# VectorE's quantiser thresholds one step behind ScalarE's in attention, units from step 12, and none in the first stage's last two tiles

### What is the reference?

```python
def nf4_quant_dequant(w):                 # w1, w2: (2752, 1024), w3: (1024, 2752)
    flat = w.reshape(-1, 64)
    absmax = max(abs(flat), axis=1)
    normalized = flat / where(absmax == 0, 1, absmax)
    idx = searchsorted((CODE[:-1] + CODE[1:]) / 2, normalized)   # 15 thresholds
    return (CODE[idx] * absmax).reshape(w.shape)

# cross-attention: batch 2, 512 queries, 1024 keys, 32 query heads, 8 key heads, width 128
q, k, v = rope(layernorm(x) @ wq), rope(ctx @ wk), ctx @ wv
attn = softmax(q @ k.T / sqrt(128) + mask)
x = x + (attn @ v) @ wo
...
x = x + (silu(x @ dq(w1).T) * (x @ dq(w2).T)) @ dq(w3).T
```

### What was edited?

In attention VectorE works through step n - 1 of the plan in step n, while ScalarE keeps step n; the lag of GpSimd's part goes from 1 to 2. The thresholds begin at step 12, where they began at step 4; the first maximum moves from step 2 to step 9 and the first normalisation from before the loop to step 10. The loads of the first two units and of the mask's second half move from before SyncE's loop to its step 1, behind the load of the second head's queries. In the projections the last two of 128 tiles have weight 0 and so get no threshold.

```diff
@@ front_stage, weight
+            if n >= 126:
+                return 0.0
@@ attention_stage
+        UNITS_FROM = 12
-        plan = Spread(len(units), [n >= 4 for n in range(ALL - 4)], sync_lag=6)
+        plan = Spread(len(units), [n >= UNITS_FROM for n in range(ALL - 4)], lag=2, sync_lag=6)
@@ SyncE, do_step, after the fetches and stores of the step
+                if n == 1:
+                    for u in range(2):
+                        nf.load_early_sync(sp, u, u, units[u][0])
+                    sp.dma_start(mk[:, QT:], tiles[:, QT:]).then_inc(mask_in[QT], 16)
@@ SyncE, before the loop
-            for u in range(2):
-                nf.load_early_sync(sp, u, u, units[u][0])
-            sp.dma_start(mk[:, QT:], tiles[:, QT:]).then_inc(mask_in[QT], 16)
             program(sp, do_step)
@@ GpSimd, do_step
+                if n == UNITS_FROM - 2:
+                    nf.norm_gpsimd(pool, 0, 0)
@@ GpSimd, before the loop
-            nf.norm_gpsimd(pool, 0, 0)
             program(pool, do_step)
@@ VectorE, do_step
-                if n == 2:
+                if n == UNITS_FROM - 3:
                     nf.max_vector(dve, 0, 0, 0)
-                for u, j in planned(plan.steps, n):
+                for u, j in planned(plan.steps, n - 1):
                     nf.step_vector(dve, u, u % 2, [j], u // 2)
```

More of the change, by code:

```diff
@@ L959, in _ @@
         def _(sp):
+            tiles = mask.rearrange("b (t p) k -> p (b t) k", p=P)
             def fetch(kind, x):
@@ L1008, in _ @@
                 sp.sem_inc(inv_out[s], 64)
-            tiles = mask.rearrange("b (t p) k -> p (b t) k", p=P)
             for t in range(QT):
                 sp.dma_start(mk[:, t], tiles[:, t]).then_inc(mask_in[t], 16)
-            for u in range(2):
-                nf.load_early_sync(sp, u, u, units[u][0])
-            sp.dma_start(mk[:, QT:], tiles[:, QT:]).then_inc(mask_in[QT], 16)
             program(sp, do_step)
```

### Where does the old version spend its time?

How to read it: one execution, slowest core, us unless ns; L and a number is a source line. 1 busy time by engine, 2 the same in 40 slices (tenths; PEclk the granted TensorE clock), 3 DMA queues, 4 the chain that set the end, 5 groups by cost and what they waited for, 6 DMA issues and landing times. The chain is left out here.

```text
span 3254.1 us, 41680 instructions
## 1 busy us (share of the span) xinstructions
PE 2975.2 (91%) x14144; PEld 2385.9 (73%) x14144; DVE 2598.3 (80%) x3708; ACT 2113.4 (65%) x2759; POOL 1029.8 (32%) x615
## 2 busy tenths in 40 slices
PE   7999999997999999999997999976269999999999
PEld 6888888885787788788786676754137777777787
DVE  5899999985888887888885999995775888888753
ACT  4786777765788788778785788861414555555521
POOL 4636177883223322323321455520000111111100
PEclk9999999998999999999998999996579999999999
DMA  5455334433122122122124343310312212222211
GB/s 176 141 171 167 122 117 140 150 121 120 62 95 76 65 85 85 63 84 88 62 72 172 113 139 125 123 39 7 100 43 72 65 65 71 65 72 84 65 39 55
DMA packets 188441, 307.37 MB, mean 94 GB/s; under 512 B 15712, under 2 KB 102752, under 8 KB 188256
## 3 DMA queue, kind: packets, MB, share of 16 engines
q1 hardware_dynamic: 188256, 305.09, 28.5%
HBM read 216.57 MB, written 88.47 MB: 94 GB/s over the span
## 5 line engine op out<-in xcount | busy, mean ns | idle before, releaser
L213 ACT ACTIVATE fr_nf_above<-fr_nf_raw,sharp 128x1024 f32<-128x1024 f32 (+1 forms) x360 | 388.0, 1098 | 103.5 <-DVE fr_nf_val L228 95.3
L228 DVE SCALAR_TENSOR_TENSOR fr_nf_val<-fr_nf_above,fr_nf_val 128x1024 f32<-128x1024 f32 (+1 forms) x336 | 402.8, 1199 | 37.5 <-ACT fr_nf_above L213 12.6
L1087 ACT ACTIVATE at_pr<-at_sc,at_low 128x1024 f32<-128x1024 f32 x256 | 294.6, 1151 | 141.3 <-DVE at_low L1135 108.7
L213 ACT ACTIVATE ff_nf_above<-ff_nf_raw,sharp 128x1024 f32<-128x1024 f32 x255 | 291.7, 1148 | 95.3 <-DVE ff_nf_val L228 72.9
L1150 DVE TENSOR_TENSOR at_ptl<-at_t,at_pth 128x512 fp32r<-128x512 f32 x512 | 326.5, 679 | 10.9 <-ACT at_pth L1097 10.5
L1135 DVE CUSTOM_DVE_ANT_0 at_sc<-at_s,at_mk 128x1024 f32<-128x1024 f32 x256 | 311.8, 1218 | 19.7 <-issue 18.4
L228 DVE SCALAR_TENSOR_TENSOR ff_nf_val<-ff_nf_above,ff_nf_val 128x1024 f32<-128x1024 f32 x238 | 303.3, 1274 | 20.4 <-ACT ff_nf_above L213 18.6
L213 ACT ACTIVATE ou_nf_above<-ou_nf_raw,sharp 128x1024 f32<-128x1024 f32 x240 | 267.3, 1117 | 78.6 <-DVE ou_nf_val L228 66.6
L1097 ACT ACTIVATE at_pth<-at_t 128x512 fp32r<-128x512 f32 x512 | 278.9, 594 | 53.4 <-PE at_t L1196 50.1
L1196 PE MATMUL at_t<-ident,at_pr 128*128 128x128 f32 x2048 | 276.0, 277 | 36.4 <-DVE at_ptl L1150 36.1
L118 PE MATMUL fr_acc<-fr_xh,fr_wh 128*128 128x512 f32 x768 | 300.9, 392 | 7.2 <-POOL fr_wl L745 5.5
(11 more groups left out here) (197 smaller groups left out, 7264.8 us busy)
## 6 DMA issues: line engine op xcount, KB each, us to landing
ff_raw<-dq SPq DMA_DIRECT2D x63, 512.0 KB, 4.0
fr_raw<-in_L_xattn_wq SPq DMA_DIRECT2D x32, 512.0 KB, 4.5
q_d<-fr_res SPq DMA_DIRECT2D x64, 256.0 KB, 2.3
rows<-q_d SPq DMA_DIRECT2D x64, 256.0 KB, 2.7
at_inv_row<-r_d SPq DMA_DIRECT2D x64, 256.0 KB, 3.5
o_d<-at_ot SPq DMA_DIRECT2D x64, 256.0 KB, 2.0
ou_oraw<-o_d SPq DMA_DIRECT2D x32, 512.0 KB, 3.6
ou_wraw<-in_L_xattn_wo SPq DMA_DIRECT2D x32, 512.0 KB, 4.0
```

Of the source, the lines that this page charges most:

```text
L213: act.activation(self.above[:, (s + j) % 2, 0:width], self.raw[:, s, 0:width], ACT.Relu, bias=self.sharp[:, j:j + 1], scale=SHARP).then_in ...
L228: dve.scalar_tensor_tensor(v, above, STEPS[j], v, ALU.min, ALU.add).then_inc(self.stepped.sem, 1)
L1087: act.activation(pr[:, n % 2], sc[:, n % 2], ACT.Exp, bias=low[:, n % 2:n % 2 + 1], scale=-1.0, accum_out=sums[:, h % 2, quarter:quarter + ...
```

### How fast was the old version?

| What | Before |
| --- | --- |
| median of 3 runs | 3266.97 us (3261.55 to 3272.63) |
| the profiled execution's own time | 3255.93 us |
| its span in the profile | 3254.1 us |
| mean granted clock of TensorE | 0.962 |
| busy over the span: TensorE, VectorE, ScalarE, GpSimd | 91%, 80%, 65%, 32% |
| 0 to 745 us (projections): TensorE, VectorE busy | 724.57, 655.60 us |
| 745 to 830 us (end of projections, start of attention): the same | 60.12, 49.98 us, granted clock 0.82 |
| 830 to 1260 us (attention): the same | 415.15, 348.50 us, granted clock 1.00 |
| 1260 to 1720 us (attention): the same | 446.01, 372.88 us, granted clock 1.00 |

### Faster or slower?

The edit saved 1.5% of the run time.

| What | Before | After |
| --- | --- | --- |
| median | 3266.16 us, 4 runs (3261.55 to 3272.63) | 3215.86 us, 4 runs (3205.11 to 3221.28) |
| ratio, 95% interval | | 0.985 (0.9833 to 0.9867) |
| span of the profiled execution | 3254.1 us | 3214.7 us |
| first instruction of attention | 756.24 us | 759.80 us |
| masked reduction of step 0 / 12 / 255 starts | 764.11 / 814.00 / 1744.61 us | 767.68 / 804.10 / 1695.26 us |

The account below looks back on a forecast made before the run. The prediction took TensorE to bound attention's steady stretch. Its terms, 15 + 9 + 2.5 - 1 = 25.5 us, taken from 3267 us gave 3241 us, range 3228 to 3257.

Parts of the forecast that it names:

- the ceiling of the steady stretch: Attention, 830 to 1720 us: TensorE's idle time, some 29 us, is all that a better order can win.
- Half of it: Attention's steady stretch: about half of TensorE's idle time, 15 us, goes; the rest comes from crowded steps that keep their work.
- The start of attention: Steps 2 to 4: query load ahead of unit loads and large mask, GpSimd's normalisation out of the way; about 9 us saved.
- the price of the two steps: Start of attention: the two steps from 2 to 4 fall from 16.3 to 7.6 us, about 3.8 each as in the steady stretch.
- The end of the first stage: End of the projections: no units in the last two tiles, 2.5 us sooner, less 1 us for the moved thresholds.
- The tail term: End of the projections: without units in the last two tiles the stage closes about 2.5 us sooner.
- The price of the move: Projections: the five or so thresholds moved to other tiles cost VectorE time, say 1 us after hiding.
- The four accumulators: Projections: they mostly hide the VectorE time of the moved thresholds, leaving say 1 us.
- The way to the other side: Thresholds one in two steps delay the subtraction or first stage's fuller tiles, some 20 us; ends near 3275; slower 0.04.

### Why the time fell by twice the forecast

**The main cause.** In attention each engine works in program order. In about every second step VectorE had a quantiser threshold (1.22 us) to add that ScalarE computed only behind its exponential of the same step. VectorE waited 1.3 us for it on average, 138.3 us in 103 waits between 830 and 1700 us, and its next reduction, ScalarE's next exponential and TensorE's transposes came late. With the additions one step behind, that wait is gone, and the 243 steps from 12 to 255 took 891.2 us in place of 930.6; these 39.4 us are most of the gain. Moving VectorE's additions (and GpSimd's part of a unit) one step back, and nothing else, did as much (888.3 us, and 3220.9 us against 3261.6 for the whole kernel). Two steps of lag gave the same (891.4 us), and so did the kernel before with ScalarE's threshold moved ahead of its exponential (888.6 us), where VectorE's order was left alone. A reduction behind a step in which VectorE added a threshold began 2.01 us after the start of its last score product before, 0.86 with the change and 0.78 with the threshold ahead of the exponential. VectorE keeps to its order even where its next work is ready: in the kernel before, the last product of one reduction's scores began at 1204.32 us and lasted 0.39 us, and the reduction still began only at 1205.94, behind VectorE's late addition. By the Trainium skill, "TensorE: Matmul & The Clock Gate", section "Architectural detail: the array is 16× 32×32, not 1× 128×128", the queues of ScalarE and VectorE are strictly first in, first out; this trace agrees.

**The step that failed: the ceiling of the steady stretch.** The prediction said that TensorE was busy 415.15 of 430.00 us and 446.01 of 460.00, that "some 29 us of idle time are all that a better order can win there", and took half, 15 us. The stretch gave 39.4 us. The mechanism was right; the ceiling was not. It was read off the busy time of the matmuls. Their modelled durations overlap the next start: a product of 512 columns is shown as 0.39 us long, while the next one starts 0.23 us behind it. A pause shorter than the overlap is no idle time in that row, and a longer one is shown too short. From step 12 to step 255, with the same instructions, the time without a busy matmul fell from 29.3 to 4.8 us; the other 15.0 us came out of time that had been shown as busy.

Other rows had the missing part in plain sight. The weight loads of the transposes stood idle for 53.0 us before and for 9.0 us after. With the change TensorE did 4.6% more instructions in the same 430 us (2336 against 2233), and the weight loads were busy 5.2% more, the matmuls 2.5%. A better ceiling comes from the step itself. By the starts of the score products 175 of the 243 steps took about 3.6 us before, and what the 68 others took beyond 3.64 us adds up to 49.6 us; after the change 230 did, and the 13 others had 9.0 us. The Trainium skill, "Perfetto Trace Analysis", section "Identifying the Most-Contended Engine", calls the matmuls' busy share a poor measure of how near TensorE is to its limit, since pipelined instructions look smaller in a trace, and names the useful arithmetic rate and the weight loads' busy share in its place. This trace agrees about the matmuls: their share rose from 96.5% to 99.0% in those 430 us, the weight loads' from 79.6% to 83.8%.

**Half of it.** The share was undersized as well as the ceiling. The prediction kept half back for crowded steps that keep their work. But of the 29.3 us of idle time that its own measure showed, 24.4 went, and of the room that the fastest steps leave (930.6 less 243 times 3.64, or 46.1 us) 39.4 were won. The crowded steps kept under 10 us.

**The start of attention.** Forecast: 9 us, from the load of the second head's queries that stood behind masks and unit loads, and from GpSimd's normalisation. Measured: 13.5 us up to step 12, of which 11.2 lie between step 2 and step 4, where the forecast looked. With only the loads put in the new order, steps 0 to 12 took 44.1 us, 4.0 to 5.8 less than with the old order, and TensorE still waited 4.17 us for the low part of that query, behind GpSimd's normalisation. All of the start's changes alone took 36.2 us up to step 12 against 49.9. The wrong term was the price of the two steps once nothing holds them. The forecast took 3.8 us each, as in the steady stretch; they took 5.2 us together, since TensorE has no products with the values before step 6, and the clock did not fall a second time there (0.61 before and 1.00 after, from 780 to 790 us). Between step 4 and step 12 another 2.0 us went: there the plan that opens at step 4 puts its first thresholds, from step 6 on, while the plan that opens at step 12 has its first in step 13.

**The end of the first stage.** Forecast: 2.5 us from the shorter tail, less 1 us for the moved thresholds. The tail term holds (9.15 to 6.16 us from ScalarE's last copy to attention, 3.0 us). The price of the move did not: the last copy came 6.5 us later (747.09 to 753.64). With thresholds moved forward VectorE had added 162 in place of 159 when it came to the first normalisation of later input rows, which began 4.9 us later (352.6 to 357.5 us), and TensorE waited 5.7 us once for these rows, against 1.1. That is 4.6 of the 6.5 us; the rest is not accounted for. The four accumulators do not hide a delay of rows that the transposes need. In the three kernels with the new weights attention started at 757.9 to 760.2 us, in the five with the old ones at 754.4 to 756.2, so this part of the change costs about 4 us. With it alone the kernel took 3265.6 us against 3261.6, a difference inside the interval of the ratio; a kernel with all but this part was not timed.

**The sum.** By the profiles 39.4 + 13.5 + 3.0 - 6.5 = 49.4 us, where 15 + 9 + 2.5 - 1 = 25.5 was forecast. The medians differ by 50.3 us, and that the two agree so well is in part luck, as the start of attention alone varied by 2 us and the unchanged stages by 18 from one profiled execution to the next. The parts alone don't add up to it: the lag gave 40.7 us and the start 25.9, since the start's even spacing of the thresholds takes 16.1 us from the steady stretch by itself, out of the same late steps that the lag removes. Before, the thresholds fell by turns on the even steps, where every second one also inverts the sums of a head, and on the odd ones; groups of four steps took 15.70 us in the first case and 15.21 in the second, and the new spacing leaves only the second. Without VectorE's wait the two cases took 14.64 and 14.70 us, no difference to speak of.

**The way to the other side.** The prediction feared that fuller steps would hold VectorE up by some 20 us in attention or in the first stage. That came true in the first stage alone, with 6.5 us.

### What carries over to other kernels?

An engine that works in program order and takes a result of the same software step from another engine may have to wait for it, and all that stands behind waits too. Take the result one step later, or have the maker do it first; here one step was enough. Read the headroom of TensorE from the period of the fastest steps, the count of instructions per window and the idle time of the weight loads, not from the matmuls' busy share. Price the steps at a pipeline's start by their own work, as they lack the later stages' products. Work that is moved out of the last tiles lands on others: look for the waits of TensorE on that engine there before calling it free.

### What did the runs show of the hardware?

In the middle of attention of the kernel before, TensorE waited 1.9 us before its transposes at 1217.52 us. The eight transposes then took 1.71 us (1.03 otherwise) and the next five products 0.61 to 0.77 us (0.39 otherwise); from 1217.5 to 1221.2 us the granted clock was 0.54, so most of it was at the lower level, 1.2 GHz. After the change a like stretch came once, behind a wait of 3.3 us, with eight such products and a granted clock of 0.51. Between steps 12 and 255 these were 5 of 2916 products before and 8 after, so the clock is no part of the steady stretch's gain. Stages that no kernel here changed took 1509.5 to 1527.2 us from one profiled execution to the next, a spread of 18 us, greater than what the first stage's weights or the order of the loads were worth.
